# A start-up in which TensorE swaps the halves of the first two pairs' keys, and VectorE, ScalarE and GpSimd share the splits and copies otherwise

### Which function is being tuned?

```
lat = layer_norm(layernorm(x)); c = layer_norm(ctx)
q = lat @ Wq;  k, v = split(c @ Wkv)
k = concat(k1*cos - k2*sin, k2*cos + k1*sin)        # halves of 32 of each head
a = softmax(clip(q @ k.T / 8, -11, 11))
x = x + (a @ v) @ Wo + bo
x = x + second_layer(layernorm(x))
```

### What does the change do?

Before the change, pair 0 alone has its keys' halves swapped by TensorE; now pair 1 has too, into `own_bank`, so its DMA swap is gone. VectorE, no longer ScalarE, copies the cosines. GpSimd, no longer VectorE, makes the first tokens' low part, and writes `spread` rounded itself, so VectorE's rounding copy is gone. The keys' weights' low parts are made in four pieces of 256 columns instead of two of 512. The first scores wait for the keys' low part only ahead of the matmul that reads it. Queues are reordered: chunk sums come later on VectorE, the second queries come later on TensorE and ScalarE, and three filler matmul groups are shorter or gone.

```diff
-WARM_UP = {"sin_T": 3, "cos_T": 0, "ctx_T": 5, "lat_T": 0, "low parts": 1, "scores": 2}
+WARM_UP = {"sin_T": 3, "cos_T": 0, "ctx_T": 4, "lat_T": 0}
 FIRST_STEPS = [("sin_T", 0), ("cos_T", 0), ("ctx_T", 0), ("lat_T", 0)]
 
-FIRST_KEYS = 4 * 128
+SWAPPED = 2
+
+KEY_PIECE = 2 * 128
...
-FIRST_BANKS = {("cos_T", 0): 3, ("sin_T", 0): 2, ("lat_T", 0): 5}
+FIRST_BANKS = {("cos_T", 0): 3, ("sin_T", 0): 2, ("lat_T", 0): 2}
...
-        wkS = sb("wkS", [128, 2, 128], fp32r)
+        wkS = sb("wkS", [128, 2, 128 * SWAPPED], fp32r)
...
-        swapped_bank = sc_bank[0]
+        swapped_bank = [sc_bank[0], own_bank]
...
@@ -558,14 +560,11 @@
             def swap_halves(j):
 
                 sp.wait_ge(s_kmul, 2 * j + 1)
-                if j >= 2:
-                    sp.wait_ge(s_krot, j - 1)
+                sp.wait_ge(s_krot, j - 1)
                 for r in range(4):
                     to, at = HALF * r, HALF * (r ^ 1)
-
-                    if j > 1 or r < 3:
-                        sp.dma_start(kswap[to:to + HALF, j % 2, :], ksin[at:at + HALF, j % 2, :])\
-                            .then_inc(s_kswap[j % 2], 16)
+                    sp.dma_start(kswap[to:to + HALF, j % 2, :], ksin[at:at + HALF, j % 2, :])\
...
-                if j:
+                if j >= SWAPPED:
...
-                if j == FIRST_KEYS // 128:
-                    pe.wait_ge(s_wk, 2)
+                if b == 0 and p % 2 == 0:
+                    pe.wait_ge(s_wk, p // 2 + 1)
...
                 t_hi, t_lo = ctxT[:, 0, 0, :], ctxT[:, 0, 1, :]
-                changed, kept = swapped_bank[:, :], key_bank(0)[:, :]
+                (hi_0, kept_hi_0), (lo_0, kept_lo_0) = weights_of(0, 0), weights_of(0, 1)
+                (hi_1, kept_hi_1), (lo_1, kept_lo_1) = weights_of(1, 0), weights_of(1, 1)
+                changed_0, changed_1 = [bank[:, :] for bank in swapped_bank]
+                kept_0, kept_1 = key_bank(0)[:, :], key_bank(1)[:, :]
                 pe.wait_ge(s_wkhi, 1)
                 pe.wait_ge(s_first_hi, 1)
-                nc.tensor.matmul(changed, wkS[:, 0, :], t_hi, start=True, stop=False)
-                nc.tensor.matmul(kept, wkA[:, 0, cols], t_hi, start=True, stop=False)
+                nc.tensor.matmul(changed_0, hi_0, t_hi, start=True, stop=False)
+                nc.tensor.matmul(kept_0, kept_hi_0, t_hi, start=True, stop=False)
+                nc.tensor.matmul(kept_1, kept_hi_1, t_hi, start=True, stop=False)
                 pe.wait_ge(s_wk, 1)
-                nc.tensor.matmul(changed, wkS[:, 1, :], t_hi, start=False, stop=False)
-                nc.tensor.matmul(kept, wkA[:, 1, cols], t_hi, start=False, stop=False)
-                keep_busy(WARM_UP["low parts"], pv_bank)
+                nc.tensor.matmul(changed_0, lo_0, t_hi, start=False, stop=False)
+                nc.tensor.matmul(kept_0, kept_lo_0, t_hi, start=False, stop=False)
+                nc.tensor.matmul(kept_1, kept_lo_1, t_hi, start=False, stop=False)
                 pe.wait_ge(s_ctxT, 1)
-                nc.tensor.matmul(changed, wkS[:, 0, :], t_lo, start=False, stop=True).then_inc(s_kswapped, 1)
-                nc.tensor.matmul(kept, wkA[:, 0, cols], t_lo, start=False, stop=True).then_inc(s_kproj, 1)
+                nc.tensor.matmul(changed_0, hi_0, t_lo, start=False, stop=True).then_inc(s_kswapped, 1)
+                nc.tensor.matmul(kept_0, kept_hi_0, t_lo, start=False, stop=True).then_inc(s_kproj, 1)
+                nc.tensor.matmul(kept_1, kept_hi_1, t_lo, start=False, stop=True).then_inc(s_kproj, 1)
+
+                pe.wait_ge(*taken("cos_T", 0))
+                nc.tensor.matmul(changed_1, hi_1, t_hi, start=True, stop=False)
+                nc.tensor.matmul(changed_1, lo_1, t_hi, start=False, stop=False)
+                nc.tensor.matmul(changed_1, hi_1, t_lo, start=False, stop=True).then_inc(s_kswapped, 1)
...
-                    pe.wait_ge(s_klo, j + 1)
+
+                    if j:
+                        pe.wait_ge(s_klo, j + 1)
+                    else:
+                        pe.wait_ge(s_khi, 1)
                     pe.wait_ge(s_qlo, j + 1)
                 if j or half:
                     pe.wait_ge(s_exp, 2 * j + half)
                 for c in range(2):
                     chunk = slice(128 * (2 * half + c), 128 * (2 * half + c) + 128)
                     for k_part, q_part in ((0, 0), (0, 1), (1, 0)):
+                        if (j, half, c, k_part) == (0, 0, 0, 1):
+                            pe.wait_ge(s_klo, 1)
...
             first_keys()
             queries(0)
-            keys(1)
             keys(2)
-            keep_busy(WARM_UP["scores"], pv_bank)
             scores(0, 0)
             keys(KEYS_AHEAD)
             values(0)
-            queries(1)
             values(1)
             scores(0, 1)
+            queries(1)
...
-                elif name in ("cos_T", "sin_T"):
+                elif name == "sin_T":
                     act.wait_ge(*made(name, b))
-
-                    dst = (cosT if name == "cos_T" else sinT)[:, :].rearrange("q (p c) -> q c p", c=SC)
-                    if name == "cos_T":
-                        nc.scalar.activation(dst, side.rearrange("q (c p) -> q c p", c=SC), ACT.Copy).then_inc(free, 1)
-                    else:
-                        act.wait_ge(s_sign, 1)
-                        nc.scalar.activation(dst, side.rearrange("q (c p) -> q c p", c=SC), ACT.Copy,
-                                             scale=sign[:, :]).then_inc(free, 1)
+                    act.wait_ge(s_sign, 1)
+
+                    nc.scalar.activation(sinT[:, :].rearrange("q (p c) -> q c p", c=SC),
+                                         side.rearrange("q (c p) -> q c p", c=SC), ACT.Copy, scale=sign[:, :])\
+                        .then_inc(free, 1)
...
-            halves = wk_in[:, 0:128].rearrange("p (h s c) -> p h s c", h=2, s=2)
-            changed = wkS[:, 0, :].rearrange("p (h s c) -> p h s c", h=2, s=2)
+            halves = wk_in[:, 0:128 * SWAPPED].rearrange("p (h s c) -> p h s c", h=2 * SWAPPED, s=2)
+            changed = wkS[:, 0, :].rearrange("p (h s c) -> p h s c", h=2 * SWAPPED, s=2)
             for i in range(2):
                 nc.scalar.activation(changed[:, :, i, :], halves[:, :, 1 - i, :], ACT.Copy).then_inc(s_wkShi, 1)
             nc.scalar.activation(wkA[:, 0, :], wk_in, ACT.Copy).then_inc(s_wkhi, 1)
             take("ctx_T", 0)
-            take("lat_T", 0)
             act.wait_ge(ld["wq"], 16)
             nc.scalar.activation(wqS[:, 0, 0:FIRST_QUERIES], wq_in[:, 0:FIRST_QUERIES], ACT.Copy).then_inc(s_wqhi, 1)
-            take("cos_T", 0)
+            take("lat_T", 0)
...
-            query_hi(0)
             act.wait_ge(ld["wv"], 16)
             nc.scalar.activation(wvS[:, 0, 0:FIRST_VALUES], wv_in[:, 0:FIRST_VALUES], ACT.Copy).then_inc(s_wvhi, 1)
+            query_hi(0)
             key_hi(0)
-
-            act.wait_ge(s_kmul, 3)
-            to, at = HALF * 3, HALF * 2
-            act.dma_start(kswap[to:to + HALF, 1, :], ksin[at:at + HALF, 1, :]).then_inc(s_kswap[1], 16)
             nc.scalar.activation(wqS[:, 0, FIRST_QUERIES:], wq_in[:, FIRST_QUERIES:], ACT.Copy).then_inc(s_wqhi, 1)
             nc.scalar.activation(wvS[:, 0, FIRST_VALUES:], wv_in[:, FIRST_VALUES:], ACT.Copy).then_inc(s_wvhi, 1)
 
             exps(0, 0)
+            key_hi(1)
             value_copy(0)
+            value_copy(1)
+            exps(0, 1)
             query_hi(1)
-            value_copy(1)
-            key_hi(1)
-            exps(0, 1)
             value_copy(2)
...
-                bank = key_bank(j) if j else swapped_bank
-                nc.vector.tensor_tensor(ksin[:, j, :], bank[:, :], sinT[:, :], ALU.mult).then_inc(s_kmul, 1)
+                nc.vector.tensor_tensor(ksin[:, j, :], swapped_bank[j][:, :], sinT[:, :], ALU.mult).then_inc(s_kmul, 1)
...
-                if j == 0:
-                    dve.wait_ge(s_kmul, 2)
-                    ins = nc.vector.tensor_tensor(krot[:, 0, :], kcos[:, 0, :], ksin[:, 0, :], ALU.subtract)
-                else:
-                    dve.wait_ge(s_kmul, 4)
-                    dve.wait_ge(s_kswap[1], 64)
-                    ins = nc.vector.tensor_tensor(krot[:, 1, :], kcos[:, 1, :], kswap[:, 1, :], ALU.add)
-                ins.then_inc(s_krot, 1)
+                dve.wait_ge(s_kmul, 2 * j + 2)
+                nc.vector.tensor_tensor(krot[:, j, :], kcos[:, j, :], ksin[:, j, :], ALU.subtract).then_inc(s_krot, 1)
...
+            dve.wait_ge(s_const, 1)
+            own(nc.vector.tensor_reduce(odd[:, :], ident.rearrange("p (a two) -> p two a", two=2)[:, 1, :], AX, ALU.add))
...
-            halves = wk_in[:, 0:128].rearrange("p (h s c) -> p h s c", h=2, s=2)
-            changed = wkS[:, :, :].rearrange("p i (h s c) -> p i h s c", h=2, s=2)
+            width = 128 * SWAPPED
+            halves = wk_in[:, 0:width].rearrange("p (h s c) -> p h s c", h=2 * SWAPPED, s=2)
```

(93 more changed lines are left out.)

### What did one profiled run look like?

How to read it: one execution, slowest core, us unless ns; L and a number is a source line. 1 busy time by engine, 2 the same in 40 slices (tenths; PEclk the granted TensorE clock), 3 DMA queues, 4 the chain that set the end, 5 groups by cost and what they waited for, 6 DMA issues and landing times.

```text
span 302.4 us, 6652 instructions
## 1 busy us (share of the span) xinstructions
PE 287.4 (95%) x2489; PEld 198.8 (66%) x2489; DVE 244.4 (81%) x453; ACT 163.9 (54%) x330; POOL 206.4 (68%) x209
## 2 busy tenths in 40 slices
PE   7898999999999999999999999999999999999983
PEld 6665676666777666666696675557686665487641
DVE  3899989856686868999877898976946699886875
ACT  3785575585633655654447356765446368314542
POOL 7178866555585659595747578598837587978763
PEclk9999999999999999999999999999999999999998
DMA  5636532121111102012201111111101200000001
GB/s 148 219 77 172 135 78 72 48 60 38 35 37 27 46 2 53 20 35 53 53 2 36 37 37 35 36 37 37 35 4 34 54 1 2 1 20 0 0 2 35
DMA packets 15375, 13.97 MB, mean 46 GB/s; under 512 B 3760, under 2 KB 10992, under 8 KB 15344
## 3 DMA queue, kind: packets, MB, share of 16 engines
q1 hardware_dynamic: 14864, 13.29, 17.2%
q10 hardware_dynamic: 480, 0.26, 0.3%
HBM read 4.89 MB, written 0.52 MB: 18 GB/s over the span
## 4 chain that ended last, share of the span: by engine, by line
PE 64%; DVE 14%; POOL 7%; issue 6%; ACT 5%; DMA 1%; SPq 1%; POOLq 0%; DVEq 0%; ACTq 0%
PE pv L707 13%; PE sc L691 13%; PE sums L728 6%; PE pj_k L601 5%; PE side L819 4%; PE pj_k L603 4%; PE pj_k L602 4%; PE side L895 3%; POOL moe L2080 3%; POOL e L2006 2%; PE side L806 2%; DVE ks L1394 2%; PE side L736 2%; POOL prod L1350 2%; DVE ksin L1506 1%
## 5 line engine op out<-in xcount | busy, mean ns | idle before, releaser
L2006 POOL TENSOR_SCALAR e<-e 128x1024 f32<-128x1024 f32 x64 | 71.7, 1120 | 57.5 <-ACT e L1012 49.8
L1012 ACT ACTIVATE e<-sc 128x1024 f32<-128x1024 f32 x64 | 65.5, 1024 | 30.6 <-PE sc L691 30.2
L691 PEld LDWEIGHTS sc<-qs,ks 64*128 64x128 f32 x768 | 49.6, 185 | 22.5 <-issue 17.6
L691 PE MATMUL sc<-qs,ks 64*128 64x256 f32 x768 | 62.5, 295 | 1.0 <-DVE ks L1394 0.7
L707 PE MATMUL pv<-e,v 128*64 128x256 f32 x496 | 60.4, 385 | 0.2
L707 PEld LDWEIGHTS pv<-e,v 128*64 128x64 f32 x496 | 32.9, 136 | 21.0 <-issue 4.7
L1999 POOL TENSOR_TENSOR krot<-kcos,kswap 128x512 f32<-128x512 f32 x30 | 40.7, 1355 | 3.4 <-issue 2.6
L1020 ACT ACTIVATE u<-pv 128x256 f32<-128x256 f32 x31 | 11.9, 385 | 53.0 <-PE pv L707 47.0
L1394 DVE TENSOR_TENSOR ks<-krot,ks 128x512 fp32r<-128x512 f32 x32 | 29.1, 909 | 0.0
L1004 ACT ACTIVATE v<-pj_k 128x512 f32<-128x512 f32 x28 | 16.8, 599 | 15.7 <-PE pj_k L603 15.3
L728 PE MATMUL sums<-e,sum_rows 128*32 128x256 f32 x384 | 23.2, 382 | 0.0
(11 more groups left out here) (339 smaller groups left out, 568.4 us busy)
## 6 DMA issues: line engine op xcount, KB each, us to landing
kswap<-ksin SPq DMA_DIRECT2D x123, 64.0 KB, 2.0
ctx_in<-in_ctx_dram SPq DMA_DIRECT2D x4, 256.0 KB, 3.8
prod<-in_L_xattn_Wkv_dram SPq DMA_DIRECT2D x2, 512.0 KB, 5.9
prod<-in_L_xattn_Wq_dram SPq DMA_DIRECT2D x1, 512.0 KB, 6.0
wo<-in_L_xattn_Wo_dram SPq DMA_DIRECT2D x1, 512.0 KB, 5.1
fwe<-in_L_ffn_We_dram SPq DMA_DIRECT2D x1, 512.0 KB, 5.1
x_in<-in_x_dram SPq DMA_DIRECT2D x1, 384.0 KB, 7.1
out_dram<-x_in SPq DMA_DIRECT2D x3, 128.0 KB, 1.9
```

The costliest lines, as they stand in the source:

```text
L691: last = nc.tensor.matmul(sc[:, h, c * NT:(c + 1) * NT], ks[rows, j % 3, k_part, chunk], qs[rows, j % 2, q_part, :], start=(k_part + q_par ...
L1012: nc.scalar.activation(e[:, j % 3, :, 2 * half:2 * half + 2, :].rearrange("p h c n -> p h (c n)"), sc[:, :, :], ACT.Exp, scale=SCALE).then ...
L2006: nc.gpsimd.tensor_scalar(a, a, EXP_HIGH, EXP_LOW, ALU.min, ALU.max).then_inc(s_clip, 1)
```

### What were the times without the change?

| | |
|---|---|
| median of 3 runs | 304.23 us |
| the profiled execution's own time | 304.17 us |
| its span in the trace | 302.4 us |
| PE (TensorE) busy | 287.4 us, 95% |
| DVE (VectorE) busy | 244.4 us, 81% |
| POOL (GpSimd) busy | 206.4 us, 68% |
| ACT (ScalarE) busy | 163.9 us, 54% |
| chain that ended last | PE 64%, DVE 14%, POOL 7%, issue 6%, ACT 5% |

### What was predicted before the run?

VectorE bounds to 28.5 us, then TensorE: VectorE's gross 3.2 us, less 1.2, 0.4 and 0.4, leaves about 1.2; plus 0.6 slack, TensorE leads by about 1.8 to 1.9, giving 302.4 us (range 301.3 to 303.8).

### What happened to the run time?

About level: a run takes 0.31% less time than it did.

The changed kernel takes 303.38 us (median of 11 runs, 303.05 to 303.91), the kernel before in the same rounds 304.28 us (304.05 to 304.62). The ratio is 0.9969, with a 95% interval of 0.996 to 0.9979: 0.90 us faster. The profiled execution's span is 301.4 us, against 302.4.

The account below looks back on a forecast made before the run.

Parts of the forecast that it names:

- VectorE sets the pace up to 28.5 us: From about 18.8 to 28.5 us VectorE bounds the kernel; after 28.6 us the chain runs through TensorE, keeping start-up gains.
- TensorE would itself be nearly 2.9 us ahead at the scores of pair 2: At pair 2's scores: TensorE's own lead nearly 2.9 us, as pair 4's products now come ahead of the chunk sums.
- 1.2 plus 0.6 us: At sums of pairs 0 and 1: VectorE's 1.2 us lead plus 0.6 slack limits TensorE's lead to about 1.8 to 1.9.
- the wait of VectorE that this makes: Given back on VectorE: about 1.2 us of new wait, as the second pair's queries are rounded after the second exponentials.
- VectorE comes out about 1.2 us ahead: VectorE's net lead: gross some 3.2 us, less about 1.2 new wait, 0.4 pieces and extra weights, 0.4 contention.
- its savings: VectorE's gross gain, some 3.2 us: spread's rounding, small reduction, tokens' low part, cheaper pair 1 rotation, earlier start.
- the small reduction: On VectorE, the small reduction behind the rounding of spread, which the change was said to remove; no separate size given.
- what is given back: Losses against VectorE's gross: about 1.2 us new wait, about 0.4 pieces and extra weights, about 0.4 contention that stays.
- the cap that I had named: At 32.9 to 33.5 us: TensorE's sums of pairs 0 and 1 need all four chunk sums, cutting its lead.
- The prices: On VectorE: pair 1's rotation about 0.69 us instead of 1.53; the added 128x512 copy of the cosines about 0.7.
- The first products and rotation start 0.3 to 0.4 us earlier: Start-up: with cosines ready sooner, the first products and rotation start 0.3 to 0.4 us earlier.
- The slower side: ScalarE's new order starves VectorE, delaying queries' low weights by more than it saves; near 305.0 us, chance of slower 0.07.

### Why was the prediction right in its direction and too large in its size?

The kernel went from 304.28 to 303.38 us, 0.90 us less, and the forecast was 1.8 to 1.9 us less (302.4, range 301.3 to 303.8). The main cause of the gain: TensorE no longer waits 1.43 us at 28.6 us for VectorE's products of pair 4. The main cause of its being half the forecast: a new wait of 0.94 us at 24.1 us, for the low part of the queries' weights. With that low part made earlier the kernel took 302.13 us.

- **VectorE sets the pace up to 28.5 us, and TensorE behind it, so that what the start-up wins stays won: right.** From the first product with the values to the first sums TensorE took 9.18 us before and 7.68 after, all of it busy, and the last sums, counted from each kernel's first key matmul, still started 0.88 us sooner.
- **TensorE would itself be nearly 2.9 us ahead at the scores of pair 2, and the chunk sums of pairs 0 and 1 would cut that to 1.2 plus 0.6 us: wrong, and this is the step that failed.** TensorE was 0.96 us ahead at those scores (they start 19.37 us after the first key matmul, against 20.33), so there was nothing to cut, and the chunk sums were ready 1.15 us ahead of it. It was held up earlier. The second queries now come behind the second exponentials; I had counted the wait of VectorE that this makes (1.2 us, measured 0.97) as VectorE's loss alone, and had not put into the sum what stood behind it in its queue. That is the 128x768 low part of the queries' weights, which TensorE needs for the third queries. It started at 22.06 us, 0.13 us behind the start of a GpSimd rotation, and took 2.03 us; before the change it had taken 0.95 us at 17.91 us, long ahead of its use. At 0.95 us it would, as an estimate, have ended 0.2 us before TensorE came for it, so the late start and the neighbour made the wait together.
- **That 302.13 us lies near the forecast is in part luck.** With the low part moved ahead of VectorE's wait TensorE came 1.97 us sooner to the scores of pair 2, not 2.9, and the chunk sums were ready 0.25 us ahead of it. The lead had about the forecast size, but TensorE's own pace set it, and not the chunk sums.
- **VectorE comes out about 1.2 us ahead: somewhat too small.** VectorE ended the chunk sums 1.54 us sooner (21.55 us after the first key matmul, against 23.09). The sum was also not quite clean: its savings (1.53, 0.43, 0.84, the small reduction's 0.20 and the 0.3 to 0.4 of an earlier start), less 0.3 us for pieces, give 3.0 to 3.1 us and not 3.2, and pieces stand a second time among what is given back.
- **The gain needs less VectorE work as well as the new order of the chunk sums: half right.** The new order alone, on the kernel before, gave 0.43 us (303.80), since 1.00 us of waiting came back at the sums, the cap that I had named. But on the changed kernel the chunk sums in their old places, ahead of the products of pair 4, cost nothing (303.31 us), and neither did giving VectorE its rounding copy of `spread` back (303.17). Only both together brought a 1.62 us wait for pair 4's products back, and 305.10 us. The parts are redundant there, so no one of them owns the gain; the new wait of 0.94 us is part of the slack that hides them.
- **The prices.** Pair 1's rotation took 0.69 us, as forecast, instead of 1.53. But that is not the price of the DMA-swapped tile: in a kernel in which DMAs swap pair 1 again it took 0.68 us, started while GpSimd was idle. The copy of the cosines took 1.07 us, not 0.7, but in a wait. "The first products and rotation start 0.3 to 0.4 us earlier" was 0.18 us for pair 0's rotation, counted from the first key matmul (3.37 against 3.55 us), since a weights' low part of 256 columns ahead of it took 0.97 us beside GpSimd, against 0.42 alone.
- **The slower side: the mechanism that I gave was the one that acted.** I had written that ScalarE's new order might starve VectorE and delay the queries' low weights. It did, and TensorE reached the first product with the values 0.54 us later, but this was not more than the change saves.
- **TensorE's swap for pair 1.** With the swap by DMA again and VectorE's order fitted to it, the kernel with the early weights went from 302.13 to 304.24 us. The swap by TensorE lets pair 1 be rotated at once; that it alone is worth all of the 2.1 us is not shown, since the order changed with it. The other parts (the copy of the cosines on VectorE, the tokens' low part on GpSimd, the smaller pieces of the keys' weights, the fewer fillers) were not tried one by one.

The prices of VectorE's operations changed with what GpSimd did beside them. In the changed kernel the low part of the queries' weights started 0.13 us behind a GpSimd rotation that ended at 23.27 us, and itself ended 0.82 us after that. By the Trainium skill ("SBUF — State Buffer", "SBUF: two separate sides") a VectorE operation with two SBUF inputs and a GpSimd operation that reads SBUF hold their shared ports for a whole instruction, and the one that comes second is blocked until the first ends. The trace agrees: the operation ended 0.82 us after the rotation, nearly the 0.95 us that it takes when it comes first.

### What carries over to other kernels?

When an instruction is moved behind a wait in an in-order queue, follow every instruction behind it to the engine that needs it, not only the queue's own total: here a wait of 0.97 us on VectorE was counted for VectorE alone, and the low part of the queries' weights behind it then cost TensorE a wait of 0.94 us. Work for a later stage (such low parts of weights) can be put into such a wait, ahead of the operation that waits: that one move took the kernel from 303.38 to 302.13 us, more than the whole change had gained. And undo parts of a change in pairs as well as singly: the old places of the chunk sums and VectorE's rounding copy each cost nothing, and 1.72 us together, by the estimate from their durations more than half of it because the chunk sums then started behind a GpSimd operation instead of ahead of it.

### What did the runs show of the hardware?

**An operation costs by its neighbour and by who comes first.** The same 128x768 subtraction on VectorE took 0.95 us in the kernel before, starting ahead of GpSimd's clip, and it was the clip that was stretched. The timeline of the kernel before:

```profile
17.91 0.95 DVE L1394 TENSOR_TENSOR wqS<-prod,wqS 128x768 fp32r<-128x768 f32 x1
18.05 1.71 POOL L2006 TENSOR_SCALAR e<-e 128x1024 f32<-128x1024 f32 x1 [1.07 <-ACT e L1012]
```

In the changed kernel a clip of that size took 1.04 us (at 17.08 us), beside VectorE products that read PSUM. There the subtraction came second, behind a rotation, and took 2.03 us. The 128x1024 rounding copy took 1.53 us behind a GpSimd clip and 0.68 us ahead of a GpSimd rotation; two chunk sums took 3.21 us behind such a rotation and 2.37 us ahead of it. VectorE's products that read PSUM took 0.67 to 0.69 us everywhere in these stretches.

**The reordering copy was dearer than straight ones.** The copy that reorders the cosines (128x512 from PSUM) took 1.07 us on VectorE and 1.09 on ScalarE; the products of the same size, read straight, took 0.68 on VectorE, and ScalarE's plain copies 0.60. That the stride of its writes is the reason was not tested by itself.

**The clock fell behind short waits.** In one execution of the kernel with pair 1's swap by DMA TensorE was busy 0.17, 0.93 and 0.25 us of three microseconds in turn. The windows view (the column ahead of the last two is the granted clock):

```profile
22.00:23.00 1.00, 0.17 (x2) 0.04 (x1) 1.00 (x3) 1.00 (x3) 0.56 (x2) 1.00 0.27 66
23.00:24.00 1.00, 0.93 (x3) 0.45 (x3) 1.00 (x2) 0.17 (x1) 1.00 (x1) 1.00 0.27 66
24.00:25.00 1.00, 0.25 (x4) 0.25 (x6) 1.00 (x2) 0.00 (x0) 0.15 (x1) 1.00 0.52 125
25.00:26.00 1.00, 1.00 (x12) 0.82 (x10) 1.00 (x3) 0.00 (x0) 0.00 (x0) 0.56 0.34 76
26.00:27.00 1.00, 1.00 (x7) 0.74 (x5) 0.50 (x1) 0.85 (x1) 0.00 (x0) 0.50 0.46 134
27.00:28.00 1.00, 1.00 (x7) 0.62 (x8) 0.42 (x1) 0.99 (x3) 0.71 (x1) 0.50 1.04 311
```

The granted clock fell from 1.00 to 0.50, that is from 2.4 to 1.2 GHz, behind them, and 16 products with the values took 2.69 us instead of 1.95. Three of this kernel's twelve executions took 306.19 to 306.59 us at a mean granted clock of 0.990, this one among them, and the nine others 303.80 to 304.45 us at 0.994 to 1.000. Why the clock fell in some executions and not in the others is not shown.
